# Host-transposed context and weights, other PSUM banks and stage orders, and a fused bias load in a cross-attention and quantized-FFN kernel

## What was changed

kernel() now hands over the context as (feature, batch, token), and Wv, w1 and w2 transposed; Wq's last column is put first and bq and bk are appended as columns to Wq and Wk; the layer-norm gain and bias come as one array. The context goes by DMA straight into ctxT, so its transposes on TensorE and ScalarE's copy of them are gone, as are Wv's transpose and the transposes and the copy of the ternary FFN weights. The keys' projection shares its PSUM bank with the transposed probabilities; values and transposed h get banks of their own. The order of the stages changes on PE, ACT and DVE, and the order of the first loads on SP. VectorE does the subtraction in Wq, GpSimd splits the value bias, and five more matmuls of ones follow the weight product.

```diff
-WARM_UP = 10
+WARM_UP, KEPT_WARM = 10, 5
...
-        TR0, TR1, PR0, PR1, scores, abs_ps = bank[0:6]
+        KP, XT, VV, HT, scores, abs_ps = bank[0:6]
...
             def load_ctx(g, r):
-                wait(sp, ctxT_full, g - 1)
-                sp.dma_start(ctx_nat[r], ctx_groups[:, bass.ds(g * G, G), :]).then_inc(ctx_in_sem[r], 16)
+                wait(sp, v_full, g - 1)
+                wait(sp, k_full, g - 1)
+                sp.dma_start(per_batch(ctxT[r]), ctx_in[:, bass.ds(g * G, G), :]).then_inc(ctx_in_sem[r], 16)
             load_x(0, 0)
-            load_ctx(0, 0)
-            for n, w in enumerate((wk, wv, wq)):
-                sp.dma_start(w_nat[n][:, :], w).then_inc(w_in, 16)
-            for dst, src in ((bias_k, bk), (wq_rest[:, E - 1:E], bq)):
-                sp.dma_start(dst, src.rearrange("(p o) -> p o", o=1)).then_inc(bias_in, 16)
-            sp.dma_start(bv_row[:, :], bv.partition_broadcast(P)).then_inc(bv_in, 16)
+            for dst, src in ((wq_nat, wq_bq), (wk_nat, wk_bk)):
+                sp.dma_start(dst, src).then_inc(w_in, 16)
+            sp.dma_start(bv_row[:, :], bv.partition_broadcast(SPLIT_ROWS[-1] + 1)).then_inc(bv_in, 16)
             sp.dma_start(mask_u8[:, :], mask).then_inc(mask_in, 16)
             load_x(1, 1)
+            load_ctx(0, 0)
+            sp.dma_start(wvT, wv).then_inc(wv_in, 16)
             load_ctx(1, 1)
-            for dst, src in ((g_in, ln_g), (b_col[:, :], ln_b)):
-                sp.dma_start(dst, src.rearrange("(p o) -> p o", o=1)).then_inc(vec_in, 16)
-            sp.dma_start(w1_nat[:, :].rearrange("p (k d) -> p k d", k=KB), w1.rearrange("(k p) d -> p k d", p=P)).then_inc(ffn_in, 16)
-            sp.dma_start(w2_nat[:, :], w2).then_inc(ffn_in, 16)
+            sp.dma_start(g_b[:, :], ln_gb).then_inc(vec_in, 16)
+            for dst, src in ((w1_in, w1), (w2_in, w2)):
+                sp.dma_start(dst, src).then_inc(ffn_in, 16)
             for g in range(2, 4):
...
+            pool.memset(bv_split, 0.0).then_inc(bv_step, 1)
...
+            def value_bias():
+
+                pool.wait_ge(bv_in, 16)
+                left = bv_row
+                for n in range(len(SPLIT_ROWS) - 1):
+                    part, rest = (t[:, n * E:(n + 1) * E] for t in (bv_parts, bv_rest))
+                    pool.wait_ge(bv_step, 2 * n + 1)
+                    pool.tensor_copy(part, left).then_inc(bv_step, 1)
+                    pool.wait_ge(bv_step, 2 * n + 2)
+                    pool.tensor_tensor(rest, left, part, ALU.subtract).then_inc(bv_step, 1)
+                    left = rest
...
                 pool.wait_ge(w_sides_ready, 2 * n + 2)
-                pool.tensor_tensor((w1_q, w2_q)[n][:, :], high, low, ALU.subtract).then_inc(w_quant, 1)
+                pool.tensor_tensor((w1T, w2T)[n], high, low, ALU.subtract).then_inc(w_quant, 1)
...
+                if isinstance(i, int) and i == 0:
+                    value_bias()
...
-                act.wait_ge(w_in, 48)
-                act.activation(last_neg[:, :], w_nat[2][:, E - 1:E], ACT.Copy, scale=-1.0).then_inc(wq_step, 1)
-                act.wait_ge(wq_step, 1)
-                act.activation(wq_rest[:, 0:E - 1], w_nat[2][:, 0:E - 1], ACT.Identity, bias=last_neg[:, :]).then_inc(wq_step, 1)
-                for n, dst in enumerate((wvT, wqk, bias_qk)):
+                for n, dst in enumerate((wqk, bias_qk)):
                     act.wait_ge(w_full, n + 1)
                     act.activation(dst[:, :], bank[n][:, 0:dst.shape[1]], ACT.Copy).then_inc(w_ready, 1)
-                act.wait_ge(w_ready, 3)
-
-            def ctxT_copy(g, r):
-                act.wait_ge(ctxT_full, g + 1)
-                wait(act, v_full, g - 1)
-                act.activation(ctxT[r][:, :], PR0[:, 0:SK], ACT.Copy).then_inc(ctxT_out, 1)
+                act.wait_ge(w_ready, 2)
+                x_norm(0, 0)
...
-            def ternary_copies():
-                act.wait_ge(ffnT_full, 1)
-                act.activation(w12T[:, :], TR1.bitcast(BF16), ACT.Copy).then_inc(ffnT_out, 1)
+                act.activation(pT[r][:, :], KP[0:S2, :], ACT.Copy).then_inc(pT_out, 1)
             def phase_a(i, r):
-                for stage, lag in ((ctxT_copy, PROJECT), (exps, SOFTMAX), (hT_affine, H_FEATURES), (xT_copy, PROJECT), (k_copy, PROJECT),
-                                   (pT_copy, SOFTMAX), (x_norm, X_STATS), (v_copy, PROJECT), (absolute, H_FEATURES)):
+                for stage, lag in ((k_copy, PROJECT), (exps, SOFTMAX), (xT_copy, PROJECT), (hT_affine, H_FEATURES), (pT_copy, SOFTMAX),
+                                   (x_norm, X_STATS), (v_copy, PROJECT), (absolute, H_FEATURES)):
+                    if stage is x_norm and isinstance(i, int) and i == 0:
+                        continue
                     if runs(i - lag):
                         stage(i - lag, (r + lag) % 2)
-                if isinstance(i, int) and i == NG + 2:
-                    ternary_copies()
...
-            def value_bias():
-
-
-
-                dve.memset(bv_split, 0.0).then_inc(bv_step, 1)
+            def value_bias_rows():
+
                 dve.wait_ge(bv_in, 16)
-                left = bv_row
-                for n in range(len(SPLIT_ROWS)):
-                    part = bv_parts[:, n * E:(n + 1) * E]
-                    dve.tensor_copy(part, left).then_inc(bv_step, 1)
-                    dve.wait_ge(bv_step, 2 * n + 2)
-                    if n < 2:
-                        rest = bv_rest[:, n * E:(n + 1) * E]
-                        dve.tensor_tensor(rest, left, part, ALU.subtract).then_inc(bv_step, 1)
-                        dve.wait_ge(bv_step, 2 * n + 3)
-                        left = rest
                 for n, row in enumerate(SPLIT_ROWS):
-                    part = bv_parts[row:row + 1, n * E:(n + 1) * E]
-                    dve.tensor_copy(bv_split[row:row + 1, :].rearrange("p (g e) -> p g e", g=G),
-                                    part.unsqueeze(1).to_broadcast([1, G, E])).then_inc(bv_ready, 1)
+                    left = bv_row if n == 0 else bv_rest[:, (n - 1) * E:n * E]
+                    dve.wait_ge(bv_step, 2 * n + 1)
+                    dve.tensor_copy(bv_split[row:row + 1, :], left[row:row + 1, :]).then_inc(bv_ready, 1)
...
-                for stage, lag in ((x_moments, X_STATS), (largest_score, SOFTMAX), (centre, SOFTMAX), (invert_sums, ATTEND), (residual, ATTEND),
-                                   (negate_mean, X_STATS), (h_norm, H_NORM), (largest, LARGEST), (h_moments, ATTEND)):
+                for stage, lag in ((x_moments, X_STATS), (largest_score, SOFTMAX), (invert_sums, ATTEND), (centre, SOFTMAX), (residual, ATTEND),
+                                   (h_moments, ATTEND), (negate_mean, X_STATS), (h_norm, H_NORM), (largest, LARGEST)):
+                    if stage is x_moments and isinstance(i, int) and i == 1:
+                        continue
                     if runs(i - lag):
                         stage(i - lag, (r + lag) % 2)
                     if not isinstance(i, int):
                         continue
+                    if i == 0 and stage is x_moments:
+                        dve.wait_ge(w_in, 32)
+                        dve.tensor_scalar(wq_rest[:, 0:E - 1], wq_rest[:, 0:E - 1], wq_last, None, ALU.subtract).then_inc(wq_step, 1)
                     if i == 0 and stage is negate_mean:
-                        value_bias()
                         mask_terms()
+                        x_moments(1, 1)
+                        value_bias_rows()
                     if i == 2 and stage is negate_mean:
...
-                    if i == NG and stage is h_moments:
+                    if i == NG and stage is largest:
...
-                    if i == NG + 1 and stage is h_moments:
+                    if i == NG + 1 and stage is largest:
...
-            pe.wait_ge(w_in, 48)
-            pe.transpose(bank[0][:, 0:E], w_nat[1][:, :], ident[:, :]).then_inc(w_full, 1)
-            pe.wait_ge(wq_step, 2)
-            pe.wait_ge(bias_in, 32)
-            pe.matmul(bank[1][:, 0:E], w_nat[0][:, :], wq_rest[:, :], start=True, stop=True).then_inc(w_full, 1)
-            pe.matmul(bank[2][:, 0:1], wq_rest[:, :], bias_k[:, :], start=True, stop=True).then_inc(w_full, 1)
+            pe.wait_ge(wq_step, 1)
+            pe.matmul(bank[0][:, 0:E], wk_nat[:, 0:E], wq_rest, start=True, stop=True).then_inc(w_full, 1)
+            pe.matmul(bank[1][:, 0:1], wq_rest, bias_k, start=True, stop=True).then_inc(w_full, 1)
+            for n in range(KEPT_WARM):
+                last = pe.matmul(bank[7][:, 0:P], ones[:, :], ones[:, :], start=True, stop=True)
+            last.then_inc(warmed_up, 1)
             pe.wait_ge(const_set, 2)
-            pe.wait_ge(w_ready, 3)
-
-            def ctx_transpose(g, r):
-                pe.wait_ge(ctx_in_sem[r], 8 * g - 8 * r + 16)
-                wait(pe, k_out, g)
-                for j in range(G):
```

(107 more changed lines are left out.)

6 lines of the change are left out of this document (removed).

## The program it belongs to

```python
# x: (64, 128, 128) f32, ctx: (64, 77, 128) f32, mask: (128, 77), all-head width 128
def xattn(query, ctx, mask, Wq, bq, Wk, bk, Wv, bv):
    q = query @ Wq.T + bq; k = ctx @ Wk.T + bk; v = ctx @ Wv.T + bv
    scores = einsum('bqe,bke->bqk', q, k) / sqrt(128)
    attn = softmax(where(mask, -1e9, scores))
    return attn @ v
def quant_act_int8(x):
    amax = max(quantile(abs(x), 0.995), 1e-5)      # over the whole tensor
    s = 127 / amax
    return clip(round(x * s), -128, 127) / s
def quant_w_ternary(w):
    gamma = mean(abs(w)) + 1e-5
    return clip(round(w / gamma), -1, 1) * gamma
def ffn(x, ln_g, ln_b, w1, w2):                    # w1 (512, 128), w2 (128, 512)
    h = layernorm(x) * ln_g + ln_b
    h = gelu(quant_act_int8(h) @ quant_w_ternary(w1).T)
    return quant_act_int8(h) @ quant_w_ternary(w2).T
x = x + xattn(layernorm(x), ctx, mask, Wq, bq, Wk, bk, Wv, bv)
x = x + ffn(layernorm(x), ln_g, ln_b, w1, w2)
```

## Where the time went without the edit

| | |
|---|---|
| median of 3 runs | 225.95 us (225.68 to 227.65) |
| profiled execution, its own time | 225.73 us |
| its span | 223.9 us |
| PE / PEld / DVE / ACT / POOL busy | 169.2 / 128.9 / 193.6 / 157.4 / 84.7 us |
| HBM read / written | 7.52 MB / 4.19 MB |
| phase A, by the timeline slices | about the first 100 us |

### Its profile

The page is one execution under the profiler, slowest core; times in us unless marked ns, Lnnn a source line. Parts: engine busy times, 40 slices in busy tenths (PEclk is TensorE's granted clock), DMA queues, the critical chain, the costliest instruction groups (busy, mean ns, idle before and its releaser), DMA issues. The chain is left out here.

```text
span 223.9 us, 4706 instructions
## 1 busy us (share of the span) xinstructions
PE 169.2 (76%) x1276; PEld 128.9 (58%) x1276; DVE 193.6 (86%) x711; ACT 157.4 (70%) x285; POOL 84.7 (38%) x162
## 2 busy tenths in 40 slices
PE   8799999999999999975344277766767393367782
PEld 7589999989999999963223122212223131156671
DVE  1666899999999999987758789999999979699993
ACT  2779989989999999854500049888867350499990
POOL 4168757743443344532100015555535200064410
PEclk9979999999999999996555559999999887559998
DMA  4763222222222000000000000000000000006675
GB/s 114 227 165 107 78 76 79 75 78 76 75 75 75 28 28 0 4 0 0 0 0 1 0 0 0 4 0 0 0 0 4 0 0 1 1 0 187 190 209 168
DMA packets 24002, 11.93 MB, mean 53 GB/s; under 512 B 1520, under 2 KB 23856, under 8 KB 23984
## 3 DMA queue, kind: packets, MB, share of 16 engines
q1 hardware_dynamic: 23984, 11.71, 18.1%
HBM read 7.52 MB, written 4.19 MB: 52 GB/s over the span
## 5 line engine op out<-in xcount | busy, mean ns | idle before, releaser
L614 ACT ACTIVATE h<-ps,deq 128x512 f32<-128x512 f32 x64 | 40.2, 685 | 32.9 <-PE ps L1387 31.9
L995 DVE MAX8 top<-ps 128x8 f16<-128x172 f32 (+1 forms) x180 | 45.4, 322 | 1.9 <-PE ps L1379 1.9
L1379 PE MATMUL ps<-w12T,hq 128*128 128x512 bf16 x64 | 20.5, 404 | 14.0 <-DVE top L995 10.8
L421 POOL TENSOR_TENSOR h<-h,minus_half 128x8 f32<-128x8 f32 (+1 forms) x20 | 27.8, 1392 | 1.9 <-POOL h L408 0.3
L587 ACT ACTIVATE h<-x_sb,h 128x127 f32<-128x127 f32 (+1 forms) x64 | 26.3, 488 | 1.6 <-DVE h L689 1.6
L679 DVE BATCH_NORM_STATS2 h<-x_sb 128x6 f32<-128x256 f32 (+1 forms) x64 | 22.9, 413 | 4.1 <-DMA x_sb<-in_x 4.1
L1410 PE MATMUL ps<-w12T,h2q 128*128 128x128 bf16 x256 | 18.7, 231 | 7.7 <-DVE h2q L1123 7.4
L1410 PEld LDWEIGHTS ps<-w12T,h2q 128*128 128x128 bf16 x256 | 15.9, 104 | 10.4 <-DVE h2q L1123 7.6
L1387 PE MATMUL ps<-hq,w12T 128*128 128x512 bf16 x64 | 20.4, 401 | 0.0
L721 DVE TENSOR_SCALAR h<-x_sb,h 128x128 f32<-128x128 f32 (+1 forms) x64 | 18.8, 361 | 1.6 <-POOL h L421 1.6
L1379 PEld LDWEIGHTS ps<-w12T,hq 128*128 128x128 bf16 x64 | 4.6, 101 | 27.0 <-DVE top L995 11.5
(11 more groups left out here) (223 smaller groups left out, 387.6 us busy)
## 6 DMA issues: line engine op xcount, KB each, us to landing
x_sb<-in_x SPq DMA_DIRECT2D x16, 256.0 KB, 3.1
out_x<-x_sb SPq DMA_DIRECT2D x15, 256.0 KB, 2.3
h<-in_ctx SPq DMA_DIRECT2D x16, 154.0 KB
h<-in_L_ffn_w SPq DMA_DIRECT2D x2, 256.0 KB, 3.9
out_x<-x_sb SPq DMA_DIRECT2D x2, 128.0 KB, 2.6
h<-in_L_xattn_Wk SPq DMA_DIRECT2D x1, 64.0 KB, 2.8
h<-in_L_xattn_Wv SPq DMA_DIRECT2D x1, 64.0 KB, 2.7
h<-in_L_xattn_Wq SPq DMA_DIRECT2D x1, 64.0 KB, 2.8
```

What stands on the lines that cost most here:

```text
L421: pool.tensor_tensor(rstd[r][:, cols], var[r][:, cols], minus_half[:, cols], ALU.pow).then_inc(rstd_ready, 1)
L614: act.activation(h2[:, n * GT:(n + 1) * GT], bank[4 + n % ZT_BANKS], ACT.Gelu, scale=deq[:, 0:1]).then_inc(gelu_out, 1)
L995: last = dve.max(dst[:, at:at + TOP], ps[:, 2 * k:2 * k + 2, n:HID:SEG2])
L1379: last = pe.matmul(bank[2 * k + j], hq[r][:, t:t + T], w1T[:, :], start=True, stop=True)
```

## Expected

The prediction took TensorE, VectorE and ScalarE as all full in phase A's steady part, with VectorE the limit after the change. Gains of 1.5 + 2.5 + 0.7 = 4.7 us gave 221.2 us, range 217.8 to 224.6.

## Timing with the edit

Faster: a run takes 3.7% less time than it did.

| | before | after |
|---|---|---|
| median of 4 runs | 226.33 us (225.68 to 227.65) | 218.49 us (218.13 to 219.38) |
| ratio, 95% interval | | 0.963 (0.959 to 0.968) |
| profiled execution, its span | 225.73 us, 223.9 us | 219.38 us, 217.6 us |
| PE / DVE / ACT busy | 169.2 / 193.6 / 157.4 us | 165.7 / 190.3 / 151.2 us |

A forecast was written before the change was run, and what follows sets the result against it.

The forecast's parts named there:

- The steady part: Phase A's steady groups: context transposes and their copy go, VectorE becomes the limit, half its 0.2 us gap won: 1.5 us.
- TensorE was called full: Phase A's steady part before the change: TensorE busy all 20.00 of 20 us, VectorE 19.25 and ScalarE 19.22.
- The start: First groups of phase A: first score 1.0 to 1.5 us earlier, second group's closer behind, clock higher; together 2.5 us.
- second group's earlier statistics: Start of phase A: GpSimd splits the value bias, so group 1's statistics come ahead of the bias rows; within the 2.5 us.
- The clock: Between 10 and 20 us: granted clock should rise from 0.83 towards 1.00, worth up to 1 us there.
- The end of phase A: Eight small transposes and one copy leave a stretch bound by latency at phase A's end: about 0.7 us.
- The way to the other side: Phase A: products wait for ScalarE to empty the shared bank, 0.25 us a group, about 229 us; slower by over 1%: 0.06.
- The search and phases B and C: The parts after phase A: claimed to be untouched by the change, with no gain or loss counted.

## Afterwards

### Why the direction was right and the gain larger than forecast

The main cause: in phase A's steady part VectorE and TensorE were at nearly the same pace, and the change relieved both at once. VectorE's new order of stages lets it start its instructions earlier, which counts only because the context transposes left TensorE at the same time. In the changed kernel, VectorE's old order alone costs 4.6 us (223.08 against 218.49 us), and four transposes a group put back on TensorE alone cost 3.0 us (221.51 us). On the kernel before, neither part alone sped up the groups: from the eighth to the fourteenth a group took 5.56 us before, 5.56 with the direct context load alone (ratio of times 0.995), and 5.56 with the new order alone (1.005). With both parts on the kernel before it took 5.43 us, and 5.43 with the whole change. These two parts are not all of it: together on the kernel before they give 224.75 us, 6.3 us short of the whole change. 4.3 us of that are missing by the fifth group, so at the start other parts of the change (loads, weight chain, the other engines' orders) are needed too.

The prediction gave 221.2 us, 217.8 to 224.6, from three terms. Measured were 218.49 us, 7.8 us less than before, where it had summed 4.7.

- The steady part, 1.5 us, by taking the context transposes and their copy off TensorE and ScalarE. This step failed: that removal alone left the pace as it was. The prediction took the 0.2 us a group that VectorE was not busy for a gap that shrinks as the other engines get lighter. But it was VectorE's own, as in the steady part it waited for no other engine: the residual started 0.32 us behind the reciprocal that takes 0.17 us and whose result it reads, and the centring 0.49 us behind the reduction that it reads. With the reciprocal put between them, the starts from the reduction to the residual span 0.88 to 0.97 us instead of 1.21 to 1.30; the second norm's statistics behind the residual give 0.22 us of it back. The reordering of VectorE's stages was in the diff and the prediction said nothing of it. The nine groups from the fifth on gave 1.8 us, close to the 1.5 said for some fourteen, but by another mechanism, so that closeness is luck.
- What VectorE's old order costs in the changed kernel, by the trace: 1.1 us in the two groups ahead of the fifth, 1.9 us over the nine from the fifth on, 1.3 us in the drain. About 1.1 us of it is GpSimd. A VectorE instruction of 0.15 us took 1.22 us, to the end of a 1.27 us GpSimd instruction that began 0.07 us ahead of it, and 0.70 us with the new order, which brings VectorE to it later. And in two groups the second norm took 1.32 us instead of 1.02 to the next instruction, where a 2.01 us GpSimd instruction began 0.13 us ahead of it instead of 0.63 us. From the fifth to the eighth group, where the whole change takes a group from 5.73 to 5.36 us, order and direct load together on the kernel before give only 5.70, mostly as VectorE then waits for TensorE's attended product; which other part of the change brings the rest, 1.0 us in all, stays open.
- TensorE was called full because its busy time was 20.00 of 20 us. It is 19.96 after. The Trainium skill, Perfetto Trace Analysis, section Identifying the Most-Contended Engine, says that matmul busy time is not a good measure of how close TensorE is to its limit, and takes the rate of arithmetic and the share of weight loads instead, while for VectorE it goes by occupancy. The trace agrees: with the direct context load alone matmul busy time was still 19.69 us in 20, while weight loads went from 19.19 to 18.02 us and VectorE, at 19.1, set the pace. A group took 5.56 us before where the prediction, counting instructions in the stretch, had 5.48.
- The start, 2.5 us. It gave 3.9 us by the fifth group, and the first scores came 2.2 us earlier where 1.0 to 1.5 were said. The direct context load alone gives 1.1 us by the fifth group, and VectorE's order 1.1 us in the changed kernel; both on the kernel before make that group 0.5 us later, so the parts do not add. The forecast of the second group's earlier statistics was right as an event (normalized at 9.34 instead of 12.40 us), but its cause was not GpSimd: with the split back on VectorE the kernel took 218.9 us. In the kernel before, VectorE got the bias vector only at 7.40 us, as the eighth load; it is the fourth after. That the new load order is what moves it rests on the traces; the order of loads was not run by itself, nor was TensorE's order of stages, so how the rest of the start's gain divides between them stays open.
- The clock. It rose from 0.83 to 1.00 between 10 and 20 us, as said. The five extra matmuls are not what holds it: without them it is also 1.00, and the time is 218.96 us. It goes with the idle stretches ahead of it. Before, TensorE idled 1.17 us ahead of its first transposes of x, and the clock was at 0.50, the 1.2 GHz level, from about 10.4 to 13.8 us; after, that stretch is 0.24 us. In kernels where TensorE idled 2 us it also worked at 0.50 for some microseconds, about 6 in one of them. What the clock was worth, up to 1 us by the prediction, is not shown: with seven extra matmuls in the kernel before with both parts it held to 14 us and the first scores came 1.4 us earlier, but the fifth group came 0.5 us later and the kernel took 225.45 against 224.75 us. The Trainium skill, TensorE: Matmul & The Clock Gate, section What's actually happening, has the two levels of 1.2 and 2.4 GHz and says that the engine's recent activity chooses between them; the trace agrees.
- The end of phase A, 0.7 us for eight ternary transposes and a copy. The drain gave 1.3 us, and VectorE's old order alone takes the 1.3 us away again. With the new order and the direct context load on the kernel before, which keeps the ternary transposes, the drain gave 0.4 us. So the order is needed, and up to 0.9 us needs something else of the change, these transposes or the orders on the other engines; no run tells them apart.
- The way to the other side, one PSUM bank shared by keys and transposed probabilities, did not come true: the changed kernel's VectorE waits for no product in the steady part.

The search and phases B and C, said to be untouched, lost 0.7 us in the profiled pair between the start of the search and the end. No experiment isolates this. The profiled execution of the changed kernel was the longest of its four (219.38 us). The kernels that differ from the changed one only at the start needed 95.2 and 95.4 us from the first scale to the end where the changed one needed 96.8 and the kernel before 95.9, so it is most likely a difference between executions.

### What to carry to other kernels

When an engine is busy 96% of a steady stage, read its starts, not only its busy time: here a step that reads the result of the step before it started later than an independent one did, and an independent step put between the two took that time for nothing. When two engines are near the same pace, a change to one alone may measure as nothing or even as a loss (0.995 and 1.005 here), and both together as a gain, so try the pair before dropping either. Work taken off TensorE at the start of a kernel can cost its clock if it leaves a gap. And look at what the second tile waits for when the order of the first loads is chosen; here that is read from the traces and not run by itself.

### What the runs showed of the hardware that was not expected

Two VectorE instructions of which the second reads the first's result start 0.31 to 0.33 us apart in the steps that come from a hardware loop, where the first, a reciprocal of 128x4, takes 0.17 us, and 0.20 to 0.22 us apart in the steps that are written out; an independent one starts 0.11 to 0.20 us behind it. Behind the reduction of 0.45 us, the reader starts at 0.49 us (in every other group of the loop 0.58 us) and an independent instruction at 0.38 us. In the three kernels in which TensorE idled 2.0 to 2.1 us early on, the granted clock then fell to 0.50. It did so for about 3 us as well in the kernel before and in the one with VectorE's new order alone, where the longest early idle was 1.2 us. In the kernel without the five extra matmuls, with gaps of 0.7 to 0.9 us, it stayed at 1.00. A VectorE instruction on 128x4 values that takes 0.15 us took 1.22 us when it started 0.07 us behind a GpSimd tensor_tensor of 1.27 us, and ended 0.02 us behind it.
